# Cross attention on one core: the 64-row matmuls, the read-outs and the fourth rotation take other places in their engines' orders

### Which function is being tuned?

```python
q = (query @ Wq).reshape(nb, q_len, H, D).transpose(0, 2, 1, 3)
k = (key @ Wk).reshape(nb, q_len, KVH, D).transpose(0, 2, 1, 3)
v = (value @ Wv).reshape(nb, q_len, KVH, D).transpose(0, 2, 1, 3)
...
q = q * cos + _rotate_half(q) * sin
k = k * cos + _rotate_half(k) * sin
k = jnp.repeat(k, GROUPS, axis=1)
v = jnp.repeat(v, GROUPS, axis=1)
scores = jnp.einsum('bhqd,bhkd->bhqk', q, k) / jnp.sqrt(jnp.float32(D))
scores = jnp.where(mask == 0, jnp.float32(-1000000000.0), scores)
attn = jax.nn.softmax(scores, axis=-1)
x = jnp.einsum('bhqk,bhkd->bhqd', attn, v)
x = x.transpose(0, 2, 1, 3).reshape(nb, q_len, H * D)
return x @ Wo
```

### What was edited?

In each step but the first, TensorE runs pieces 2 and 3 of the 64-row matmuls before tile 0 of the output projection, not after it. ScalarE does the second read-out before the high part of the last query, not after the middle part of the one before it. VectorE multiplies for the fourth rotation (index 3) before the first out_lo2, not after it; the addition of that rotation stays behind it. The steps' number, the work in them and the order behind the 16th step are the same.

```diff
@@ TensorE, step2
                 if not first:
                     if hf == 1:
                         pe.wait_ge(wo_lo, count(2 * i + 6))
-                    projected(0)
                     attend2(i - 1, 2)
                     attend2(i - 1, 3)
+                    projected(0)
                     projected(1)
                     projected(2)
@@ ScalarE, step2
                 query(3)
                 middle(i, hf, 2)
+                if not first:
+                    out_hi2(i - 1, 1)
                 query(4)
                 middle(i, hf, 3)
-                if not first:
-                    out_hi2(i - 1, 1)
                 middle(i, hf, 4)
@@ VectorE, step2
                 def turn(n):
                     multiply(a2, i, hf, n, cos, [sin[0:64], sin[64:128]])
-                    if n > 2:
-                        combine(a2, i, hf, n)
...
                 if not first:
                     probs_lo(i - 1, 0)
                     probs_lo(i - 1, 1)
+                turn(3)
                 lo(0)
-                turn(3)
+                combine(a2, i, hf, 3)
                 turn(4)
+                combine(a2, i, hf, 4)
                 add(0)
                 lo(1)
```

### What did one profiled run look like?

The page is one execution under the profiler, slowest core; times in us unless marked ns, Lnnn a source line. Parts: engine busy times, 40 slices in busy tenths (PEclk is TensorE's granted clock), DMA queues, the critical chain, the costliest instruction groups (busy, mean ns, idle before and its releaser), DMA issues.

```text
span 852.2 us, 14080 instructions
## 1 busy us (share of the span) xinstructions
PE 732.4 (86%) x5022; PEld 590.0 (69%) x5024; DVE 600.3 (70%) x984; ACT 364.2 (43%) x950; POOL 527.1 (62%) x470
## 2 busy tenths in 40 slices
PE   5669896679598998989898898989889898988683
PEld 5558795567476776878677686867768686776561
DVE  6896879885584766657575665757676575766887
ACT  4577787543342335244233523423342342333322
POOL 4764657756593749458565945856594586557235
PEclk9989999889898999999999999999999999999786
DMA  8000000013212010201201020120102010000002
GB/s 303 2 0 2 2 1 24 20 57 112 80 58 75 1 50 0 74 0 49 74 0 49 0 74 0 49 72 2 49 0 74 0 49 12 0 25 2 1 3 96
DMA packets 9518, 32.80 MB, mean 38 GB/s; under 512 B 1296, under 2 KB 1424, under 8 KB 7056
## 3 DMA queue, kind: packets, MB, share of 16 engines
q1 hardware_dynamic: 9104, 31.37, 10.6%
q0 software_dynamic: 384, 1.05, 0.4%
HBM read 30.32 MB, written 2.10 MB: 38 GB/s over the span
## 4 chain that ended last, share of the span: by engine, by line
PE 43%; POOL 19%; DVE 19%; issue 10%; ACT 5%; DMA 2%; SPq 0%; POOLq 0%; DVEq 0%; ACTq 0%
PE bank L338 11%; PE bank L340 10%; PE bank L339 10%; PE bank L536 5%; POOL rot_sb L1072 4%; POOL q2l_sb L957 4%; POOL rope_s_sb L957 3%; DVE o2l_sb L1306 2%; ACT o2h_sb L674 2%; POOL xn_sb L957 2%; DVE vdl_sb L1296 2%; PE bank L455 2%; DVE pT1l_sb L1362 1%; POOL wql_sb L957 1%; POOL rest_sb L957 1%
## 5 line engine op out<-in xcount | busy, mean ns | idle before, releaser
L338 PE MATMUL bank<-woh_sb,o2h_sb 128*128 128x512 f32 x256 | 110.3, 431 | 41.1 <-DVE o2l_sb L1306 41.1
L338 PE MATMUL bank<-xTh_sb,wqh_sb 128*128 128x512 f32 (+1 forms) x320 | 122.5, 383 | 1.7 <-DVE xn_sb L1282 1.0
L340 PE MATMUL bank<-xTh_sb,wql_sb 128*128 128x512 f32 (+1 forms) x320 | 119.3, 373 | 0.0
L339 PE MATMUL bank<-xTl_sb,wqh_sb 128*128 128x512 f32 (+1 forms) x320 | 119.2, 372 | 0.0
L339 PE MATMUL bank<-wol_sb,o2h_sb 128*128 128x512 f32 x256 | 104.8, 409 | 0.0
L340 PE MATMUL bank<-woh_sb,o2l_sb 128*128 128x512 f32 x256 | 104.6, 409 | 0.0
L1312 DVE TENSOR_TENSOR x_sb<-x_sb,bank 128x512 f32<-128x512 f32 x64 | 43.8, 684 | 69.1 <-PE bank L340 68.7
L338 PEld LDWEIGHTS bank<-woh_sb,o2h_sb 128*128 128x128 f32 x256 | 50.6, 198 | 60.0 <-issue 42.2
L1095 POOL TENSOR_TENSOR s_sb<-s_sb,rs_sb 128x512 f32<-128x512 f32 x30 | 30.7, 1046 | 94.0 <-DVE rs_sb L1418 94.0
L1306 DVE TENSOR_TENSOR o2l_sb<-both,o2h_sb 128x1024 fp32r<-128x1024 f32 x32 | 39.2, 1224 | 59.3 <-ACT o2h_sb L674 59.2
L1277 DVE TENSOR_TENSOR rot_sb<-bank,cos_sb 128x512 f32<-128x512 f32 x80 | 55.1, 689 | 30.4 <-PE bank L340 21.4
(11 more groups left out here) (222 smaller groups left out, 2359.4 us busy)
## 6 DMA issues: line engine op xcount, KB each, us to landing
wq_raw_sb<-wq SPq DMA_DIRECT2D x9, 1024.0 KB, 7.1
wo_raw_sb<-wo SPq DMA_DIRECT2D x8, 1024.0 KB, 4.7
wv_raw_sb<-wv SPq DMA_DIRECT2D x9, 256.0 KB, 2.7
wk_raw_sb<-wk SPq DMA_DIRECT2D x9, 256.0 KB, 2.9
x_sb<-x SPq DMA_DIRECT2D x8, 256.0 KB, 7.7
wq_raw_sb<-ctxT SPq DMA_DIRECT2D x2, 1024.0 KB, 5.0
out<-x_sb SPq DMA_DIRECT2D x8, 256.0 KB, 2.0
s_sb<-mask SPq DMA_DIRECT2D x4, 128.0 KB, 5.1
```

The costliest lines, as they stand in the source:

```text
L338: nc.tensor.matmul(o, lhs[0], rhs[0], start=first, stop=False)
L339: nc.tensor.matmul(o, lhs[0], rhs[1], start=False, stop=False)
L340: return nc.tensor.matmul(o, lhs[1], rhs[0], start=False, stop=last)
```

### How long did it take before?

| | |
|---|---|
| Median of 3 runs | 853.53 us (853.15 to 854.04) |
| Profiled execution | 854.07 us |
| Its span | 852.2 us |
| PE (TensorE matmul) busy | 732.4 us, 86% |
| PEld (weight load) busy | 590.0 us, 69% |
| DVE (VectorE) busy | 600.3 us, 70% |
| ACT (ScalarE) busy | 364.2 us, 43% |
| POOL (GpSimd) busy | 527.1 us, 62% |

### What happened to the run time?

The kernel now needs 4.0% less time.

The changed kernel takes 819.06 us (median of 4 runs, 818.53 to 819.75) against 853.66 us before (4 runs): a ratio of 0.9595, 95% interval 0.9579 to 0.9612. That is 34.6 us less. The profiled execution's span fell from 852.2 us to 816.7 us.

The account below looks back on a forecast made before the run. TensorE was taken to bound the cross attention through its wait for the second read-out. 853.5 us less 33 us of waits and 2 us of slower matmuls gave about 819 us, range 812 to 829 us.

Parts of the forecast that it names:

- What bounds the kernel: Cross attention: TensorE bounds it; its repeated wait is ahead of tile 2, 16 waits, 41.1 us, about 38 us winnable.
- The new stall in steps of hf 1: Ahead of the second 64-row pair: about 0.7 us wait, as the fourth rotation's multiplies delay VectorE's first low half.
- Steps of hf 0: TensorE in steps of hf 0: no stall before the pair and almost none at tile 2 expected.
- The sum of the waits: TensorE's waits in cross attention: 38 us won, less 5.6 us of new stalls, put at 33 us.
- The term of 5.6 us for steps of hf 1: Ahead of the 64-row pair: 0.7 us lost in each of 8 steps of hf 1, 5.6 us.
- The clock: Slower matmuls right behind the wait in one step in four or so: perhaps 2 us comes back.
- The side on which it could have ended otherwise: VectorE's late first low half stalls the 64-row pair over 3 us each step: about 860 us; slower had chance 0.02.

### Why was the prediction right in its time and wrong in two of its terms?

The main cause is where ScalarE reads out the second pair of 64-row matmuls (pieces 2 and 3). Before, that read-out stood behind the last query's high part and a middle part that waits for GpSimd. Tile 2 of the output projection needs the low half that VectorE makes from it (the second low half), and TensorE waited 2.3 to 3.2 us for it in each of 15 steps. With ScalarE's move alone the kernel took 815.9 us (854.4 us before on that chip); with the read-out moved ahead of the middle part only, 830.7 us; with everything but ScalarE's move, 851.1 us (854.4 us before on that chip too). TensorE's reordering alone gave 854.2 us, a ratio of 1.0003.

**What bounds the kernel: right.** The prediction named TensorE, its 41.1 us of waits for the second low half, and the order on ScalarE behind them. The waits ahead of the output projections fell to 8.3 us.

**The new stall in steps of hf 1: right.** It put the stall ahead of the second pair at 0.7 us, because VectorE's multiplies push the first pair's low half back, and saw tile 2 start without a wait. The trace shows 0.71 us, and tile 2 right behind tile 1. Among the eight steps the first has 1.16 us, and the last waits 0.70 us ahead of tile 2 instead.

**Steps of hf 0: wrong.** The step that failed is "in steps of hf 0 I expect no stall before the pair and almost none at tile 2". There was none before the pair, but tile 2 waits 0.77 us in each of seven, 5.4 us in all. The mistake was to take VectorE's addition of a rotation (L1289) at the length it had before, about 0.7 to 0.8 us, in a new place beside GpSimd. VectorE, GpSimd and TensorE after, in one such step:

```profile
568.73 1.37 DVE L1289 TENSOR_TENSOR rot_sb<-rot_sb,rope_s_sb 128x512 f32<-128x512 f32 x1
573.32 1.38 DVE L1289 TENSOR_TENSOR rot_sb<-rot_sb,rest_sb 128x512 f32<-128x512 f32 x1
...
569.50 1.61 POOL L957 TENSOR_TENSOR xn_sb<-rot_sb,q2h_sb 128x512 f32<-128x512 f32 x1
...
572.99 1.16 POOL L957 TENSOR_TENSOR rope_s_sb<-rot_sb,q2h_sb 128x512 f32<-128x512 f32 x1
...
576.68 0.49 PE L338 MATMUL bank<-woh_sb,o2h_sb 128*128 128x512 f32 x1 [0.77 <-DVE o2l_sb L1306]
```

The same addition and the same remainder in a step of hf 0 before:

```profile
592.09 1.17 POOL L957 TENSOR_TENSOR xn_sb<-rot_sb,q2h_sb 128x512 f32<-128x512 f32 x1
...
596.07 0.78 DVE L1289 TENSOR_TENSOR rot_sb<-rot_sb,rest_sb 128x512 f32<-128x512 f32 x1
```

The addition that starts at 573.32 meets a GpSimd instruction begun at 572.99 and ends at 574.70, 0.55 us behind it: 1.38 us, against 0.78 us in the kernel before. The addition at 568.73 stretches GpSimd's remainder from 1.17 us to 1.61 us, and the next rotation waits for that remainder. The two together are 0.60 + 0.44 = 1.04 us on the way to the second low half, more than the 0.77 us that TensorE waits. The Trainium skill, page "SBUF — State Buffer", section "SBUF: two separate sides", says that VectorE, in an operation with two SBUF inputs, and GpSimd take turns at a shared pair of ports and that the one that comes second "fully blocks". These rows agree in the main: VectorE's addition ends 0.55 us behind the GpSimd instruction that it met, where alone it takes 0.69 us. The overlap itself was not put to a test of its own. Both kernels with ScalarE's move but without VectorE's part have 0.34 us here in place of 0.77, so the tests tie 0.43 us of the wait to VectorE's new order, and that the overlap makes it is read from the rows.

**The sum of the waits: 33 us forecast, 27.4 us measured.** The term of 5.6 us for steps of hf 1 was about right (5.4 us ahead of the pair and 0.7 us ahead of one tile). What lacks is the 5.4 us of steps of hf 0. The sum itself was rounded twice: the 41.1 us less the wait behind the 16th step (2.15 us) are about 39 us, which it put at 38, and 38 less 5.6 is 32.4, which it called 33; the two slips all but cancel.

**The clock: 2 us forecast, about 8.4 us measured.** The prediction saw slower matmuls behind one wait in four or so and said that "perhaps 2 us of that comes back". That was far too small. In the kernel before, TensorE ran at half its clock behind 5 of the 15 waits. Tile 2 of such a step and of an undisturbed one, from its first matmul to the transposes behind its twelve (L392):

```profile
412.33 0.79 PE L338 MATMUL bank<-woh_sb,o2h_sb 128*128 128x512 f32 x1 [2.72 <-DVE o2l_sb L1306]
...
416.52 0.60 PE L392 MATMUL bank<-const_sb,xn_sb 128*128 128x128 f32 x4
...
488.04 0.50 PE L338 MATMUL bank<-woh_sb,o2h_sb 128*128 128x512 f32 x1 [2.77 <-DVE o2l_sb L1306]
...
490.94 0.60 PE L392 MATMUL bank<-const_sb,xn_sb 128*128 128x128 f32 x4
```

The same places, and the longest slow stretch ahead of them, with the granted clock third from the end (the columns are the stretch, its length, the busy time of PE, PEld, DVE, ACT and POOL, the clock, DMA share and GB/s):

```profile
259.40:265.00 5.60, 5.53 (x14) 4.32 (x15) 0.54 (x2) 1.67 (x3) 4.20 (x4) 0.50 0.00 0
...
412.30:415.50 3.20, 3.17 (x8) 2.56 (x9) 0.49 (x1) 1.67 (x3) 2.46 (x3) 0.55 0.00 0
488.00:491.20 3.20, 3.16 (x15) 2.58 (x16) 0.56 (x2) 1.68 (x3) 2.46 (x3) 1.00 0.00 0
```

The twelve matmuls of tile 2 take 4.19 us where the granted clock is 0.55 in the first 3.2 us, and 2.90 us where it is 1.00: 1.3 us are lost. Three of the five slow tiles lost 1.3 us each, one 1.5 us, and the one at 259.48 lost 2.4 us, about 7.9 us together, near the 8.4 us by which the busy time fell. The prediction's 2 us are about 0.5 us for each of four steps. After the change every stretch of about 35 us in the loop has a granted clock of 1.00, and TensorE's busy time there is 8.4 us shorter.

So the forecast of 819 us met the measured 819.06 us because two errors of 5.6 us (waits) and 6.4 us (clock) cancelled, which is luck. The side on which it could have ended otherwise, a stall of over 3 us ahead of the second 64-row pair, did not come: it is 0.7 us.

Two of the three parts of the change are no help. With ScalarE's move alone the kernel took 815.9 us (ratio 0.9554), with VectorE's added 819.3 us (0.9606), with TensorE's added 816.9 us (0.9561); the whole change has 0.9595. The intervals of these ratios are wide enough to overlap, so the times alone do not show it, but the waits on TensorE point the same way: 10.9 us, 13.7 us, 10.8 us, and 13.7 us for the whole.

### What carries over to other kernels?

When TensorE waits for a read-out, look first at what stands ahead of that read-out in the reading engine's own order: an instruction that waits for a third engine there holds back all behind it, and here moving the read-out ahead of it brought all of the gain without touching the work. Price the slow matmuls behind a wait as well as the wait: here they were a quarter of the gain. An operation of VectorE with two inputs in SBUF should be priced by where GpSimd is at that moment, and not by its length elsewhere.

### What did the runs show of the hardware?

Waits of TensorE between 2.2 and 3.2 us brought its clock down to the lower level, 1.2 GHz of 2.4 GHz, only sometimes. In the kernel before 5 of 15 did, and two of nearly the same length came out differently: 2.77 us without (488.04) and 2.73 us with (562.44). With TensorE's reordering alone it was 4 of 15, with the whole change less ScalarE's move 5 of 15, behind waits of 2.20 to 2.27 us. In the five kernels with ScalarE's second read-out moved, no wait in the 15 steps was followed by slow matmuls; the longest were 2.20 us once and 1.74 us otherwise. So the length of one wait does not decide it alone, and what else does stays open. One regularity stands in the rows: with the kernel before, with TensorE's reordering alone and with the whole change less ScalarE's move, four of the slow tiles each lie four steps apart (412.33, 562.44 and 712.62 before, behind 259.48). Behind the 16th step, where TensorE idles for more reasons, the wait of 2.15 us is followed by slow matmuls in all eight kernels traced. The Trainium skill, page "TensorE: Matmul & The Clock Gate", Part 1, gives 1.2 GHz as the clock of an idle engine, and says that the point at which matmuls turn fast again varies from run to run. The rows agree in that slow matmuls come only behind idle time, and that the slow stretch differs in length: over 5 us behind 259.48, about 3 us behind 412.33. Two waits of the kernel before, in TensorE's timeline:

```profile
488.04 0.50 PE L338 MATMUL bank<-woh_sb,o2h_sb 128*128 128x512 f32 x1 [2.77 <-DVE o2l_sb L1306]
...
562.44 0.79 PE L338 MATMUL bank<-woh_sb,o2h_sb 128*128 128x512 f32 x1 [2.73 <-DVE o2l_sb L1306]
```

The first matmul behind the wait takes 0.50 us at the full clock and 0.79 us at the half.
